# Lag of the plain scores cut from 22 slots to 16 in an attention and FP4 feed-forward block, with the lists of four engines placed anew

### Which function is being tuned?

```python
def fp4_quant_dequant(x):
    xb = x.reshape(x.shape[:-1] + (x.shape[-1] // 16, 16))
    scale = jnp.maximum(jnp.max(jnp.abs(xb), axis=-1, keepdims=True) / 6.0, 1e-12)
    idx = jnp.searchsorted(_MID, jnp.abs(xb / scale))
    return (_GRID[idx] * jnp.sign(xb / scale) * scale).reshape(x.shape)

# attention on xn = layernorm(x): q, k with rotary positions, k and v repeated 4 times
scores  = jnp.einsum('bthd,bshd->btsh', q, k) * scale
probs   = softmax(scores, axis=2)
context = jnp.einsum('btsh,bshd->bthd', probs, v)
attn    = context @ Wo.T + bo
# feed-forward, every product with both sides through fp4_quant_dequant
ffn     = fp4_linear(silu(fp4_linear(xn, w_gate)) * fp4_linear(xn, w_up), w_down)
out     = x + attn + ffn
```

### Which lines change?

The lag becomes 16 slots. The four transposes of maxima per batch (`mT`) move to slots 5, 13, 21 and 29, groups 1, 2, 3 and 0 of the next batch. Some other units move by a few slots: `qrot`, `hT`, the down projections and `out`. On VectorE the input's magic numbers move from slot 19 to 8, and the hidden layer's scales and magic numbers from 11, 24, 22, 28 to 12, 22, 14, 26. GpSimd's list is reordered, each half of the hidden layer closer together. SyncE loads Q and K of the batch one ahead at the start of a batch in place of the batch two ahead near its end. In the opening, the weights are transposed at slot 22, GpSimd's rounding of the weights waits for the input's inverse scales (`s_xr`), no longer for the second normalised batch (`s_xn`), and ScalarE's third square root (`deviation(2)`) moves behind.

```diff
--- before.py
+++ after.py
@@ -72,18 +72,18 @@
 
 
 
-LAG = 22
+LAG = 16
 LAST_SCORES = SLOTS - LAG
-WEIGHTS = 16
-UNITS = {0: ("xqT", 0, 0), 2: ("gate", 0, 0), 4: ("up", 0, 0), 5: ("mT", 0, 2),
+WEIGHTS = 22
+UNITS = {0: ("xqT", 0, 0), 2: ("gate", 0, 0), 4: ("up", 0, 0), 5: ("mT", 0, 1),
          6: ("gate", 0, 1), 7: ("xnT", 2, 0), 8: ("up", 0, 1), 9: ("k", 2, 0), 11: ("q", 2, 0),
-         12: ("gate", 0, 2), 13: ("qrot", 2, 0), 14: ("up", 0, 2), 15: ("v", 2, 0),
-         16: ("gate", 0, 3), 17: ("mT", 0, 3), 18: ("up", 0, 3), 20: ("hT", -1, 0),
-         21: ("mT", 1, 0), 22: ("hT", -1, 1), 24: ("hT", -1, 2),
-         29: ("out", -1, 0), 31: ("mT", 1, 1)}
-FIRST_UNITS = {13: ("xnT", 2, 0), 15: ("k", 2, 0), 17: ("q", 2, 0), 19: ("qrot", 2, 0),
-               21: ("mT", 1, 0), 23: ("v", 2, 0), 31: ("mT", 1, 1)}
-DOWN = (25, 26, 27)
+         12: ("gate", 0, 2), 13: ("mT", 0, 2), 14: ("up", 0, 2), 15: ("v", 2, 0),
+         16: ("gate", 0, 3), 17: ("qrot", 2, 0), 18: ("up", 0, 3), 19: ("hT", -1, 0),
+         20: ("hT", -1, 1), 21: ("mT", 0, 3), 22: ("hT", -1, 2), 27: ("out", -1, 0),
+         29: ("mT", 1, 0)}
+FIRST_UNITS = {13: ("xnT", 2, 0), 15: ("k", 2, 0), 19: ("q", 2, 0), 21: ("qrot", 2, 0),
+               25: ("v", 2, 0), 29: ("mT", 1, 0)}
+DOWN = (23, 24, 25)
 
 ORDER = (("T", 0), ("s", -1), ("T", 1), ("u", 0), ("c", 0), ("u", 1),
          ("T", 2), ("s", 0), ("T", 3), ("s", 1), ("s", 2))
@@ -123,7 +123,7 @@
 
     if i < 0:
         return ("v", 0, 0) if i == -1 else None
-    return ("mT", i, 1) if i < NB else ("out", i - 2, 0)
+    return ("mT", i, 0) if i < NB else ("out", i - 2, 0)
 
 
 def block_kernel(nc, x, wqT, wqrT, wkkT, wvT, woT, bq2, bk2, bv_rows, bo_row, ctx_rows, w_ffn,
@@ -399,10 +399,34 @@
                              repeated(q_scr, g * 3 * 32 * S, 24, GH * S, GH * S, 3)).then_inc(s_q[g], 16)
 
             def body(i, par, st):
+                if "S" in st:
+                    for j in range(3):
+                        store_k(0, j)
+                    for g in range(KV):
+                        store_q(0, g)
+                    for g in range(KV):
+                        load_q(0, 0, g)
+                    return
+                if i == -1:
+                    for half in range(2):
+                        sp.wait_ge(s_k[half], 3 * 16)
+                    for j in range(3):
+                        store_k(1, j)
+                    load_max(0, 0, 0)
+                    for g in range(KV):
+                        sp.wait_ge(s_q[g], 16)
+                        store_q(1, g)
+                    return
+                if "B" in st:
+                    load_q(i + 1, 1 - par, 0)
+                    sp.wait_ge(s_kw, 3 * 16 * (i + 2))
+                    load_k(sp, i + 1, 1 - par, 0)
                 if "O" in st:
                     gather_sums(sp, i - 1, 1)
+                if "B" in st:
+                    load_q(i + 1, 1 - par, 1)
                 if "C" in st:
-                    load_max(i, par, 2)
+                    load_max(i, par, 1)
                 if "O" in st:
                     sp.wait_ge(s_drec, i)
                     gate(sp, s_rep, 16 * (i - 1))
@@ -411,37 +435,29 @@
                     sp.wait_ge(s_dw, 2 * 16 * i)
                     gate(sp, s_ctxn, i - 1)
                     sp.dma_start(rep[:, :], repeated(d_scr, 0, 16, S, S, HD)).then_inc(s_rep, 16)
+                if "B" in st:
+                    load_q(i + 1, 1 - par, 2)
+                    load_k(sp, i + 1, 1 - par, 1)
+                    load_q(i + 1, 1 - par, 3)
+                if "C" in st:
+                    load_max(i, par, 2)
                 if "A" in st:
                     for half in range(2):
                         gate(sp, s_k[half], 3 * 16 * (i + 2))
                     for j in range(3):
                         store_k(i + 2, j)
+                if "C" in st:
+                    gather_sums(sp, i, 0)
+                    load_max(i, par, 3)
+                if "A" in st:
                     for g in range(KV):
                         gate(sp, s_q[g], 16 * (i + 2))
                         store_q(i + 2, g)
-                if "C" in st:
-                    load_max(i, par, 3)
-                if "A" in st:
-                    load_q(i + 2, par, 0)
-                    load_q(i + 2, par, 1)
-                    if "S" not in st:
-                        sp.wait_ge(s_kw, 3 * 16 * (i + 3))
-                        load_k(sp, i + 2, par, 0)
-                if "C" in st:
-                    gather_sums(sp, i, 0)
-                if "B" in st:
-                    load_max(i + 1, 1 - par, 0)
-                if "A" in st:
-                    load_q(i + 2, par, 2)
                 if "O" in st:
                     sp.wait_ge(taken["out"], i)
                     sp.dma_start(out[i - 1], ob[:, :]).then_inc(s_out, 16)
                 if "B" in st:
-                    load_max(i + 1, 1 - par, 1)
-                if "A" in st:
-                    load_q(i + 2, par, 3)
-                    if "S" not in st:
-                        load_k(sp, i + 2, par, 1)
+                    load_max(i + 1, 1 - par, 0)
 
             def load_rest():
                 for b in range(EARLY, NB):
@@ -627,9 +643,6 @@
                 act.wait_ge(s_ones, 7)
                 for half in range(2):
                     load_k(act, 0, 0, half)
-                deviation(2)
-                nc.scalar.activation(warm[:, :], eps[:, :], ACT.Exp)
-
             def copy_weights():
                 act.wait_ge(s_wT, 1)
                 nc.scalar.copy(wgT[:, :], scT[:, 0, 0:FF]).then_inc(s_wTc, 1)
@@ -681,6 +694,8 @@
                 us = units(i, st)
                 for n in range(SLOTS):
                     if "W" in st and n == WEIGHTS:
+                        deviation(2)
+                        nc.scalar.activation(warm[:, :], eps[:, :], ACT.Exp)
                         copy_weights()
                     if "C" in st and (n % 2 == 0 or ended(i, n)):
                         exponential(i, 2 * n)
@@ -948,13 +963,13 @@
                     if "B" in st:
                         if n == 6:
                             input_scales(i + 1, 1 - par)
-                        if n == 19:
+                        if n == (18 if i == -1 else 8):
                             input_magic(i + 1, 1 - par)
                     if "F" in st:
-                        if n in (11, 24):
+                        if n in (12, 22):
                             hidden_scales(i, n // 16, par)
-                        if n in (22, 28):
-                            hidden_magic(i, n // 28, par)
+                        if n in (14, 26):
+                            hidden_magic(i, n // 26, par)
 
             iterate(dve, body, prepare)
 
@@ -1069,43 +1084,45 @@
                 nc.gpsimd.tensor_tensor(ctxn[:, :], ctxn[:, :], rep[:, :], ALU.mult).then_inc(s_ctxn, 1)
 
             def body(i, par, st):
+                if "C" in st:
+                    split_max(i, 1)
                 if "O" in st:
                     mask_context(i - 1, 1)
-                if "C" in st:
-                    split_max(i, 2)
                 if "B" in st:
                     place_v(i + 1, 1 - par)
                 if "F" in st:
                     hidden(i, 0, par)
-                    hidden(i, 1, par)
-                if "A" in st:
-                    split_k(i + 2)
-                if "C" in st:
-                    split_max(i, 3)
                 if "B" in st:
                     pool.wait_ge(s_xr, i + 2)
                     pool.wait_ge(ready["xnT"], i + 2)
                     quotient(flat(1 - par), xst, s_xv)
+                if "C" in st:
+                    split_max(i, 2)
+                if "F" in st:
+                    hidden(i, 1, par)
+                if "B" in st:
+                    pool.wait_ge(s_xm, i + 2)
+                    rounding(flat(1 - par), xmag[:, :], xst, s_xt, i + 1, s_xq)
+                if "A" in st:
+                    split_k(i + 2)
                 if "F" in st:
                     quotient_h(i, 0, par)
-                if "A" in st:
-                    split_q(i + 2)
-                if "F" in st:
-                    hidden(i, 2, par)
+                    rounding_h(i, 0, par)
+                if "C" in st:
+                    split_max(i, 3)
                 if "O" in st:
                     divide_context(i - 1)
                 if "C" in st:
                     mask_context(i, 0)
+                if "F" in st:
+                    hidden(i, 2, par)
+                    hidden(i, 3, par)
+                if "A" in st:
+                    split_q(i + 2)
+                if "F" in st:
+                    quotient_h(i, 1, par)
                 if "B" in st:
                     split_max(i + 1, 0)
-                    pool.wait_ge(s_xm, i + 2)
-                    rounding(flat(1 - par), xmag[:, :], xst, s_xt, i + 1, s_xq)
-                if "F" in st:
```

(8 more changed lines are left out.)

### Where does the old version spend its time?

How to read it: one execution, slowest core, us unless ns; L and a number is a source line. 1 busy time by engine, 2 the same in 40 slices (tenths; PEclk the granted TensorE clock), 3 DMA queues, 4 the chain that set the end, 5 groups by cost and what they waited for, 6 DMA issues and landing times.

```text
span 1046.3 us, 16932 instructions
## 1 busy us (share of the span) xinstructions
PE 1001.9 (96%) x5705; PEld 387.2 (37%) x5705; DVE 885.4 (85%) x1232; ACT 700.2 (67%) x1371; POOL 608.2 (58%) x907
## 2 busy tenths in 40 slices
PE   2699999999999999999999999999999999999996
PEld 1323234334343433434343343434334343433434
DVE  7688899999998988888898888888888888888841
ACT  1147576776767777676777767677776767677793
POOL 6515638375574837657483765748376574835453
PEclk8669799999999999999999999999999999999998
DMA  5421112111021211102121110211111111110000
GB/s 177 125 73 32 30 34 58 41 50 40 19 65 34 57 40 50 41 22 61 36 57 41 49 42 25 58 35 57 41 49 40 29 55 35 58 40 3 12 14 33
DMA packets 38697, 48.59 MB, mean 46 GB/s; under 512 B 18385, under 2 KB 25298, under 8 KB 38610
## 3 DMA queue, kind: packets, MB, share of 16 engines
q1 hardware_dynamic: 38274, 46.63, 15.1%
q10 hardware_dynamic: 336, 0.87, 0.3%
HBM read 33.59 MB, written 12.58 MB: 44 GB/s over the span
## 4 chain that ended last, share of the span: by engine, by line
PE 86%; DVE 9%; ACT 2%; DMA 1%; issue 1%; POOL 1%; POOLq 0%; SPq 0%; DVEq 0%
PE cps L571 23%; PE scT L559 21%; PE sc L546 19%; PE misc L513 7%; DVE negm L806 4%; PE misc L535 4%; PE misc L526 2%; PE misc L521 2%; PE misc L485 2%; PE misc L500 1%; PE misc L487 1%; ACT probs L677 1%; PE misc L474 1%; PE misc L479 1%; DVE bstat L708 1%; ACT xnT L652 1%
## 5 line engine op out<-in xcount | busy, mean ns | idle before, releaser
L677 ACT ACTIVATE probs<-scT 128x512 f32<-128x512 f32 x984 | 535.0, 595 | 230.5 <-PE scT L559 223.9
L806 DVE TENSOR_REDUCE negm<-sc 128x2 f32<-128x1024 f32 x512 | 609.7, 1212 | 92.3 <-PE sc L546 88.7
L559 PE MATMUL scT<-Q,K 75*128 75x512 bf16 x984 | 379.4, 386 | 2.5 <-ACT probs L677 2.5
L546 PE MATMUL sc<-K,Q 72*128 72x512 bf16 x1024 | 358.7, 391 | 17.9 <-DMA Q<-q_scr 11.3
L571 PE MATMUL cps<-probs,V 128*32 128x512 f32 x2048 | 275.9, 611 | 0.5 <-ACT probs L677 0.5
L559 PEld LDWEIGHTS scT<-Q,K 75*128 75x128 bf16 x984 | 96.9, 99 | 257.1 <-ACT probs L677 185.0
L546 PEld LDWEIGHTS sc<-K,Q 72*128 72x128 bf16 x1024 | 100.7, 100 | 115.0 <-DVE negm L806 30.4
L1028 POOL TENSOR_TENSOR hh<-gt,up 128x352 f32<-128x352 f32 x64 | 62.7, 979 | 134.3 <-ACT up L661 111.7
L1017 POOL TENSOR_TENSOR hh<-hh,hmag 128x704 f32<-128x704 f32 x32 | 53.8, 1680 | 65.1 <-DVE hmag L761 65.1
L571 PEld LDWEIGHTS cps<-probs,V 128*32 128x32 f32 x2048 | 40.4, 108 | 91.2 <-ACT probs L677 60.0
L1013 POOL TENSOR_TENSOR hh<-hh,hst 128x704 f32<-128x704 f32 x32 | 44.3, 1385 | 29.0 <-DVE hst L877 29.0
(11 more groups left out here) (123 smaller groups left out, 1040.4 us busy)
## 6 DMA issues: line engine op xcount, KB each, us to landing
Q<-q_scr SPq DMA_DIRECT2D x64, 288.0 KB
q_scr<-qp SPq DMA_DIRECT2D x64, 96.0 KB, 1.9
K<-k_scr SPq DMA_DIRECT2D x90, 48.0 KB
x_all<-x SPq DMA_DIRECT2D x16, 256.0 KB, 6.4
rep<-d_scr SPq DMA_DIRECT2D x16, 256.0 KB, 3.3
out<-ob SPq DMA_DIRECT2D x16, 256.0 KB, 2.0
k_scr<-kp SPq DMA_DIRECT2D x48, 32.0 KB
Q<-mrow SPq DMA_DIRECT2D x64, 12.0 KB
```

The source lines that it names most:

```text
L546: nc.tensor.matmul(sc[:, q % NS, :], Q[0:KC, par, h, t * P:t * P + P], K[0:KC, par, h // GH, :], start=True, stop=True).then_inc(s_sc, 1)
L559: nc.tensor.matmul(transposed(b, e), K[0:KM, par, g, c * P:c * P + P], Q[0:KM, par, GH * g + j, :], start=True, stop=True).then_inc(s_scT, 1)
L677: nc.scalar.activation(probs[:, e % NP, :], transposed(b, e), ACT.Exp, scale=SCALE).then_inc(s_exp, 1)
L806: nc.vector.tensor_reduce(negm[:, g, col:col + 2], sc[:, q % NS:q % NS + 2, :], AX.X, ALU.max, negate=True).then_inc(s_max, 1)
```

### What were the times without the change?

| | before |
|---|---|
| median of 3 runs | 1047.36 us (1045.38 to 1047.59) |
| profiled execution, its own time | 1048.13 us |
| span of that execution in the trace | 1046.3 us |
| TensorE (PE) busy | 1001.9 us, 96% |
| VectorE (DVE) busy | 885.4 us, 85% |
| ScalarE (ACT) busy | 700.2 us, 67% |
| GpSimd (POOL) busy | 608.2 us, 58% |
| mean granted TensorE clock | 0.968 of full |
| TensorE in the chain that ended last | 86% |

### Did it help?

| | before | after |
|---|---|---|
| median | 1047.47 us (1045.38 to 1047.62) | 1032.99 us (1031.68 to 1033.36) |
| span in the trace | 1046.3 us | 1031.5 us |
| mean granted TensorE clock | 0.968 | 0.985 |

The account below looks back on a forecast made before the run. TensorE was held to bound the steady batches, VectorE and waits the opening. The opening's -13 us, +2.6 for score multiplications and about +1 for units sum to -9.4: 1038 us, from 1029 to 1047.

Parts of the forecast that it names:

- The opening as a sum: Opening, up to the first transposed score: VectorE and waits are the bound there, and the change takes 13 us off.
- six maxima fewer: Opening: with a lag of 16, six maxima of 1.18 us each leave it, -7.1 us.
- 7.2 us wait for split maxima: Opening: TensorE's wait behind GpSimd's rounding mostly goes, through a later transpose and earlier input magic numbers, -5 us.
- VectorE's operation stretched by GpSimd: Opening: GpSimd's later start on the weights spares VectorE part of a 2.03 us operation, -1 us.
- first batch's mean clock of 0.89: First batch: granted clock of 0.89, left as it is, with no term in the sum.
- The feared wait: Steady batches: a new VectorE wait for GpSimd stops the score ring, +16 us, about 1054 us; slower given 0.11.
- twelve score multiplications: Where TensorE is full: twelve score multiplications come back at 0.21 us each, +2.6 us.
- units that no longer hide behind waits: Units that waits hid before now cost time, about +1 us.

### Why was the prediction right in its range and short in its size?

The forecast was 1038 us, 9.4 us faster; the kernel took 1032.99 us, 14.5 us faster.

**The main cause** lies in the first 130 us, not in the steady batches. The first transposed score comes 12.2 us earlier, mainly because the first maxima now reach it sooner (their transpose and their load stand elsewhere in the lists, and the lead is shorter). Batch 0, from there to VectorE's copy of its context, takes 62.8 us in place of 70.3: VectorE's side work no longer crowds the end of the batch, TensorE waits less for maxima, and its granted clock stays at full, where it was at half for 13.7 us before. Later batches and the end give about 5 us of these 19.7 us back.

**The opening as a sum was right, its parts were not, and that they made up for each other was luck.** The forecast had -13 us there: 7.1 for six maxima fewer (the lead cut from 22 slots to 16), 5 of the 7.2 us wait for split maxima, 1 for VectorE's operation stretched by GpSimd. Measured -12.2. With the lag alone put back to 22 the first transposed score ran at 53.9 us, so the lists and slots are worth 8.4 us and the lag 3.8 (up to 5.8 against a second trace with the same opening at a higher clock). The step that failed is the price of a maximum taken as the price of a slot of lag: at lag 16 VectorE has idle time among its maxima, 4.2 us from 25 to 50 us (20.8 us busy), 1.5 us of it a wait for GpSimd ahead of the input's magic numbers, which have no wait at lag 22 (23.7 us busy by the same windows). How much of the rest is the lag and how much the lower clock of that trace (0.50 from 35 to 45 us, 1.00 at lag 22) no run separates.

**The wait was two things in a row.** The forecast held it to the slot of the transpose and to the input's magic numbers. With the transpose of the kernel before moved from slot 21 to 27 alone, the time hardly moved (0.9982) and a 5.0 us wait for the load of the maxima appeared in place of the 7.2 us wait: the load stood in the DMA queue's list behind the stores of q. With that load moved too, the first transposed score ran 6.1 us earlier than in the kernel before, and the kernel took 1042.1 us in place of 1047.1. The change's lists have both.

**GpSimd's stretch was read rightly.** VectorE's 128x32 scale operation took 2.03 us beside GpSimd's rounding of the weights, and 0.18 us after the change, when that rounding starts behind it. The Trainium skill ("GPSIMD Engine Reference", 1. Specifications) says that GpSimd shares its SBUF interfaces with VectorE, with contention for VectorE's instructions in a two-port performance mode or with two SBUF inputs; this pair of rows agrees that the two engines contend, but no row tells the mode of this operation. The forecast put 1 us of the opening on it; no run tells what it was worth there. The row after:

```profile
21.10 0.18 DVE L766 TENSOR_SCALAR xst<-xst 128x32 f32<-128x32 f32 x1
```

**Batch 0 is the step that was missing.** The forecast read the first batch's mean clock of 0.89 and left it as it is, though the change moves some of the work that caused it: a term put at nothing that measured -7.5 us. Before, VectorE took statistics (of later batches' inputs) and hidden-layer work in slots 20 to 28 on top of one maximum per slot; TensorE waited for maxima three times (0.37, 0.39 and 0.90 us), then ran at half clock for 13.7 us with two more waits. With the statistics alone moved out of those slots in the kernel before, the clock stayed at full, batch 0 took 63.0 us in place of 70.3, and the kernel 1040.5 us: 7.0 us for one line. That shows what the crowd cost. The change itself leaves the statistics where they were and thins the same slots by moving hidden-layer and input work, so its own share is shown only in part. With one of the hidden layer's operations put back into the crowd of the changed kernel, and GpSimd's rounding behind it, longer waits and a short dip came back; batch 0 took 1.8 us more, and the kernel 2.9 us more by the medians. The lag has a share too: with 22 slots in the changed kernel batch 0 took 2.2 us more, with a dip of its own. Which of the other moves carry the rest of the 7.5 us was not tried one by one; one candidate is GpSimd's work beside VectorE's, since the hidden layer's first magic-number operation took 1.21 us in that crowd before and 0.49 us after.

**The feared wait did not come; a smaller one did, of another kind.** The forecast's way to the other side was a new wait of VectorE for GpSimd of 1 us in each of 16 batches. From 120 to 1000 us the trace after shows no wait of VectorE for GpSimd. Yet a steady batch went from 60.90 to 61.15 us. In the trace after there is a gap of 0.25 us between score tiles where the transposes of the hidden layer now stand at slots 19 and 20, one slot after a feed-forward product:

```profile
516.49 0.66 PE L537 MATMUL misc<-ident,hh 128*128 128x128 f32 x4
...
517.64 0.60 PE L562 MATMUL sc<-K,Q 72*128 72x512 bf16 x2
518.33 0.39 PE L575 MATMUL scT<-Q,K 75*128 75x512 bf16 x1
```

```profile
517.19 0.58 ACT L678 COPY hT<-misc 128x512 f32<-128x512 f32 x1 [1.12 <-PE misc L537]
...
518.32 0.10 PEld L575 LDWEIGHTS scT<-Q,K 75*128 75x128 bf16 x1 [0.58 <-ACT probs L690]
```

Two tiles of 0.215 us each from 517.64 end at about 518.07, and the next starts at 518.33. By the second fence ScalarE copies the transposes (517.19 to 517.77) ahead of its next exponential, and the transposed tile at 518.33 waits for that exponential. The gap is there with these unit slots at a lag of 16 and of 22 alike, and not in the kernel before. That the slots make it is argued from these rows: they were not tried alone. Of the 3.8 us that batches 1 to 13 lose, this is 2.6 in ten batches; the other 1.2 fall in batches 1 to 3 and were not looked into.

**What twelve score multiplications cost where TensorE is full** was put at 2.6 us, with 1 us more for units that no longer hide behind waits. The last two batches took 1.7 us longer, the stretch behind them 0.7 us less; with the lag at 22 and the new lists the last two batches took 106.2 us against 106.8, so the lag's own share there is 0.7 us, less than the 2.6 us of work that it moves; why was not tried.

### What carries over to other kernels?

When an engine-bound kernel has a slow stretch with a lower granted clock, look for the side work of the feeding engine a few microseconds ahead of the drop: three waits of less than 1 us each, 1.7 us in all, stood ahead of a drop that cost 7 us here, and moving about 3 us of VectorE's work (four pieces of some 0.7 us) within the batch took it away. When a wait names one engine, follow the data on to its next consumer before you move anything: the list of a DMA queue behind it can hold the same time. And do not price a slot of lead by its work alone: six slots of 1.18 us each were worth 3.8 us here, since the engine had idle time to fill.

### What did the runs show of the hardware?

Short waits can be enough for the granted clock to drop, and small differences decide. In batch 0, before, waits of 0.37, 0.39 and 0.90 us within 8 us were followed by 13.7 us at the lower level (1.2 of 2.4 GHz). With the lag back at 22 one wait of 0.89 us was followed by 6.9 us of it, and with one operation put back into the crowd waits of 1.04 and 0.82 us by 3.4 us. With the statistics moved, four waits of at most 0.65 us were followed by no drop, nor were three of at most 0.81 us after the change. In these five traces the longest single wait was 0.89, 0.90 and 1.04 us with a drop and 0.65 and 0.81 us without; the sums of the waits overlap (0.9, 1.7 and 1.9 us with a drop, 1.4 and 1.6 without). Five traces make no rule, and how long the clock stayed down does not follow the waits: what decides stays open. In two kernels with the same code in the opening the clock was at 0.50 or 0.84 from 35 to 45 us, and the opening's length differed by 2.0 us.

An operation of VectorE can take many times longer beside GpSimd's work: 2.03 us against 0.18 us for the 128x32 scale operation. And a load that is ready waits behind the waits of the list that it stands in: with the transpose moved alone the maxima were copied by 50.6 us and their load was issued at 58.82, behind stores that waited for GpSimd; moved ahead of them in the list it was issued at 50.16.
